# One B product moved from GpSimd to ScalarE, and two forms of instruction replaced, in a selective scan

### What does this kernel compute?

```python
deltaA = jnp.exp(delta[..., None] * A)                        # (tokens, 384 channels, n states)
dBu    = delta[..., None] * Bm[:, :, None, :] * u[..., None]  # the B product
h[t]   = deltaA[t] * h[t-1] + dBu[t]                          # the scan over 2048 tokens
y      = jnp.einsum('bldn,bln->bld', h, Cm) + u * D           # the C product, summed over the states
```

### What does the change do?

ScalarE makes seven of the eight B products of a pair and GpSimd one; ScalarE's seventh follows its sixth at the end of a pair. GpSimd's B product multiplies by a column of B that is broadcast along the 384 columns with stride zero (a tensor-tensor instruction), instead of by a scalar for each partition (a tensor-scalar instruction). VectorE's carry adds a tile of zeros in PSUM, instead of multiplying by 1.0; the zeros are written once for each block.

```diff
-ACT_PARTS = 6
+ACT_PARTS = 7
...
                     for e in range(ACT_PARTS, 8):
                         b, m = e // 2, e % 2
-                        pool.tensor_scalar(bu_t[:, i, b, :, m, :], dtu_t[:, 4 * c + b],
-                                           b_t[:, bass.ds(s * 2 + ((4 * c + b) * 2 * pairs + 2 * i + m), 1)], None,
-                                           ALU.mult).then_inc(s_prod_pool, 1)
+                        col = (4 * c + b) * 2 * pairs + 2 * (s + i) + m
+                        pool.tensor_tensor(bu_t[:, i, b, :, m, :], dtu_t[:, 4 * c + b],
+                                           b_t[:, col:col + 1].unsqueeze(2).broadcast_to([P, UNITS, D64]), ALU.mult).then_inc(s_prod_pool, 1)
...
-                                if u_ < ACT_PARTS:
+                                for e in range(ACT_PARTS * u_ // UNITS, ACT_PARTS * (u_ + 1) // UNITS):
                                     if end != "last" or i == 0:
-                                        times_b(s + 2 * i, 1 - i, c, u_)
+                                        times_b(s + 2 * i, 1 - i, c, e)
                                     elif c + 1 < NC:
-                                        times_b(0, 0, c + 1, u_)
+                                        times_b(0, 0, c + 1, e)
...
+                dve.wait_ge(s_bt, k + 1)
+                link(dve.memset(bank[:, 7, 0:UNITS], 0.0))
+
                 def carry(s, i, done):
 
                     dve.wait_ge(s_scan, s * UNITS + done)
-                    dve.tensor_scalar(state[:, bass.ds(s, 1), :].rearrange("p a (g h) -> p (a g) h", h=2),
-                                      h_slot[:, NJ * i:NJ * i + NJ, :, CK], 1.0, None, ALU.mult).then_inc(s_carry, 1)
+                    dve.tensor_tensor(state[:, bass.ds(s, 1), :].rearrange("p a (g h) -> p (a g) h", h=2),
+                                      h_slot[:, NJ * i:NJ * i + NJ, :, CK], bank[:, 7, 0:UNITS].rearrange("p (g h) -> p g h", h=2),
+                                      ALU.add).then_inc(s_carry, 1)
```

### What did one profiled run look like?

How to read it: one execution, slowest core, us unless ns; L and a number is a source line. 1 busy time by engine, 2 the same in 40 slices (tenths; PEclk the granted TensorE clock), 3 DMA queues, 4 the chain that set the end, 5 groups by cost and what they waited for, 6 DMA issues and landing times.

```text
span 3150.6 us, 42624 instructions
## 1 busy us (share of the span) xinstructions
PE 2580.6 (82%) x11706; PEld 1119.3 (36%) x11706; DVE 2372.3 (75%) x2615; ACT 2006.8 (64%) x3111; POOL 1843.6 (59%) x1033
## 2 busy tenths in 40 slices
PE   5878788887888877877777787778559998999998
PEld 2344332443333433433343343433423222222233
DVE  4599956899765988989898998885728887878621
ACT  2788845878636877788788787782222565656640
POOL 1399951799903999999999999994130000000000
PEclk9799988999998899999999999998676999999999
DMA  3312100221103000201110011002032001000000
GB/s 49 76 37 61 31 14 18 75 50 48 27 0 74 27 30 30 50 29 28 30 50 30 30 30 30 28 29 48 0 93 88 11 6 31 5 11 1 1 0 20
DMA packets 64882, 104.53 MB, mean 33 GB/s; under 512 B 15852, under 2 KB 23023, under 8 KB 64688
## 3 DMA queue, kind: packets, MB, share of 16 engines
q1 hardware_dynamic: 62320, 95.47, 11.2%
q0 software_dynamic: 2464, 7.87, 1.3%
HBM read 77.20 MB, written 16.52 MB: 30 GB/s over the span
## 4 chain that ended last, share of the span: by engine, by line
POOL 39%; PE 35%; DVE 9%; issue 9%; ACT 4%; DMA 2%; SPq 1%; DVEq 0%; ACTq 0%; POOLq 0%
POOL region L495 31%; POOL region L474 7%; PE bank L1307 6%; PE bank L1320 5%; PE bank L1336 5%; DVE region L888 3%; PE bank L1211 2%; PE bank L1178 2%; PE bank L1090 2%; PE bank L1426 2%; PE bank L1194 2%; PE bank L1377 1%; PE bank L1123 1%; DVE region L817 1%; DMA spare<-c_row 1%
## 5 line engine op out<-in xcount | busy, mean ns | idle before, releaser
L495 POOL TENSOR_TENSOR region<-region,c_row 128x1024 f32<-128x1024 f32 x576 | 1245.6, 2203 | 10.7 <-DVE region L888 10.3
L888 DVE TENSOR_TENSOR_SCAN region<-weights,state,bank 128x512 f32<-128x512 f32 x864 | 1037.9, 1270 | 154.7 <-PE bank L1194 135.1
L1178 PE MATMUL bank<-region,fold 128*64 128x512 f32 x2304 | 679.7, 672 | 328.6 <-POOL region L495 311.3
L1194 PEld LDWEIGHTS bank<-ident,region 128*128 128x128 f32 x4608 | 541.4, 151 | 542.6 <-DVE region L888 270.9
L1194 PE MATMUL bank<-ident,region 128*128 128x128 f32 x4608 | 689.1, 296 | 24.5 <-DVE region L888 11.3
L641 ACT ACTIVATE region<-scratch,spare 128x384 f32<-128x384 f32 x1152 | 690.9, 601 | 18.0 <-PE bank L1194 16.9
L969 DVE TENSOR_REDUCE max_part<-bank 128x1 f32<-128x512 f32 x768 | 478.3, 683 | 128.7 <-PE bank L1307 128.2
L665 ACT ACTIVATE weights<-scratch,a 128x512 f32<-128x512 f32 x576 | 413.3, 717 | 170.9 <-DVE region L888 169.2
L725 ACT ACTIVATE scratch<-bank 128x1024 f32<-128x1024 f32 x384 | 372.8, 1021 | 231.5 <-PE bank L1336 231.4
L665 ACT ACTIVATE weights<-spare,a 128x512 f32<-128x512 f32 x576 | 412.1, 715 | 150.2 <-DVE region L888 148.3
L474 POOL TENSOR_SCALAR region<-scratch,spare 128x384 f32<-128x384 f32 x384 | 476.9, 1263 | 5.3 <-ACT scratch L634 5.3
(11 more groups left out here) (197 smaller groups left out, 1864.8 us busy)
## 6 DMA issues: line engine op xcount, KB each, us to landing
c_row<-c_rows SPq DMA_DIRECT2D x384, 128.0 KB, 2.9
spare<-region SPq DMA_DIRECT2D x12, 384.0 KB, 6.6
scratch<-region SPq DMA_DIRECT2D x12, 384.0 KB, 6.9
delta_rows<-region SPq DMA_DIRECT2D x6, 768.0 KB, 4.1
spare<-delta_rows SPq DMA_DIRECT2D x6, 768.0 KB, 8.3
scratch<-delta_rows SPq DMA_DIRECT2D x6, 768.0 KB, 8.5
qk_parts<-scratch SPq DMA_DIRECT2D x12, 384.0 KB
qk_parts<-region SPq DMA_DIRECT2D x12, 384.0 KB
```

Of the source, the lines that this page charges most:

```text
L495: pool.tensor_tensor(group[:, :, 0:CK], group[:, :, 1:CK + 1], c_row[:, i, :].unsqueeze(1).broadcast_to([P, 2, CK]), ALU.mult).then_inc(s_ ...
L888: dve.tensor_tensor_scan(h_slot[:, NJ * i + j, half, 1:CK + 1], a_slot[:, (UNITS * i + u_) % A_SLOTS, :], bn(BU_BANK + (UNITS * i + u_) % ...
L1178: ins = pe.matmul(bank[D64 * half:D64 * half + D64, j, :], fold[:], h_slot[:, NJ * i + j, half, 0:CK], start=first, stop=last, tile_positi ...
L1194: ins = pe.transpose(bank[:, BU_BANK + (UNITS * i + u_) % BU_BANKS, b * P:(b + 1) * P], bu_t[:, i, b, u_].rearrange("p n d -> p (n d)"), i ...
```

### What were the times without the change?

| | |
|---|---|
| median of 3 runs | 3148.23 us (3146.14 to 3154.12) |
| the profiled execution | 3152.43 us, its span 3150.6 us |
| busy, share of the span | TensorE 82%, VectorE 75%, ScalarE 64%, GpSimd 59% |
| chain that ended last | GpSimd 39% (line 495 31%, line 474 7%), TensorE 35%, VectorE 9%, issue 9%, ScalarE 4% |
| C products (line 495), whole span | 576, 1245.6 us busy |
| GpSimd's B products (line 474) | 384, 476.9 us busy, mean 1263 ns |
| ScalarE's B products (line 641) | 1152, 690.9 us busy, mean 601 ns |
| scans (line 888), two groups | 864 and 288, 1037.9 and 330.0 us busy |
| carries (line 868) | 144, 165.8 us busy, mean 1151 ns |

### Faster or slower?

Change in run time: -8.7%.

The changed kernel takes 2876.81 us (median of 4 runs, 2875.9 to 2879.27) against 3148.98 us before: 0.9135 of the time, 95% interval 0.9119 to 0.9151, so 272 us less. The forecast had the direction and its reason, GpSimd's shorter sum, but 2950 us was too high, and so was the lower end of its range, 2900 us.

What follows compares the result with a forecast made beforehand. ScalarE and VectorE, at about 7.6 us a pair, were to replace GpSimd at 8.87 us as the bound; with waiting 7.8 us, so 1.05 us less for 192 pairs, 200 us, giving 2950 us, range 2900 to 3030.

Steps and rivals of the forecast that it cites:

- GpSimd's shorter sum: Scan, each pair: GpSimd sets the pace at 8.87 us and would need only 7.2 to 7.6 us after the change.
- its new form at 0.83 us: GpSimd's remaining B product in a pair: 384 columns at the C product's tensor-tensor rate, 0.83 us, at worst today's 1.24 us.
- The feared slow handling of an operand with stride zero: GpSimd's B product: if it took 3.0 us, a pair would take 9.4 us and the kernel about 3250 us.
- The carry shrank to a few tenths of a microsecond: VectorE's carry of six columns in the scan: from 1.22 us to a few tenths with the new form.
- the pair at 7.8 us: Scan: a pair takes 7.8 us after the change, 1.05 us less for each of 192 pairs, 200 us.
- the pace pass to ScalarE and VectorE at about 7.6 us: Scan: the pace moves from GpSimd at 8.87 us a pair to ScalarE and VectorE, close together at about 7.6 us.
- ScalarE was priced at 7.56 us: ScalarE in a pair: six exponentials with a product at 1.17 us and one more product of 0.54 us, 7.56 us.
- VectorE was priced at 7.6 us: VectorE in a pair: six scans at 7.34 us and a carry of a few tenths, about 7.6 us.
- The 0.2 us for waiting: Scan: engines waiting for each other and for TensorE raise a pair from about 7.6 us to 7.8 us.
- the beginnings of the chunks: Scan: the chunks' beginnings, together with the memset of the zeros three times, weigh a few us.

### Why the direction was right and the time too high

**The main cause.** GpSimd set the pace of the scan's 192 pairs before, without a gap, and its work for a pair shrank from 8.87 us (three C products 6.4, two B products 2.4) to 7.22 us (6.43 and 0.79). Over the pairs that makes some 313 us, of which 36 us are lost again, mostly at the boundaries of the chunks; the three scans together are 276 us shorter in the profiles, the kernel 272 us by the medians. With the product moved to ScalarE alone and both old forms kept, a pair took 7.66 us and the kernel 2931.6 us, 211 us less than the 3142.7 us measured beside it. With both new forms and no move, a pair took 8.00 us and the kernel 2976.3 us. With the move and the new carry but GpSimd's old product, a pair took 7.66 us and the kernel 2919.0 us. In all three the pair's length is the sum of GpSimd's own instructions.

**What the forecast had right.** It took GpSimd as the limit, priced its new form at 0.83 us by the rate of the C product (measured: 0.79 us from its start to the next, 0.85 us by itself), and so GpSimd's sum at 7.2 us at best. The feared slow handling of an operand with stride zero did not show. The carry shrank to a few tenths of a microsecond as said: 0.14 us.

**The step that failed: the pair at 7.8 us.** The forecast let the pace pass to ScalarE and VectorE at about 7.6 us and added 0.2 us for waiting on each other. The pace did not pass so: in steady stretches GpSimd has no gap after the change either, and the three engines come out level at its 7.22 us. Three terms were too large:

- ScalarE was priced at 7.56 us by one stretch of the trace before, in which an exponential with a product took 1.17 us and a product 0.54 us. After the change a product's step (from its start to the next instruction's) is 0.51 us, an exponential's 0.61 us, and the pair 7.21 us. The stretch was no outlier: over 1250 to 1800 us of the trace before, 166 of ScalarE's 252 product steps without a gap take 0.54 us or so, and only 70 take 0.51 us. With the move alone and both old forms, 378 of 388 take 0.51 us; with both new forms and no move, 137 of 287. So ScalarE takes 1.12 us for an exponential and a product, instead of 1.17, in the runs in which it makes seven products, whatever the forms; why is open.
- VectorE was priced at 7.6 us, from six scans at 7.34 us and a carry. The 7.34 us belonged to the longest such rows of the trace before, whose median is 7.14 us; after, six scans and the carry take 7.10 to 7.2 us.
- The 0.2 us for waiting came to nothing: in steady stretches GpSimd and ScalarE are busy for 150.00 us of 150, VectorE for 149.84. There a pair takes as long as the engines' own sums and no longer.

At 7.21 us instead of 7.8 the estimate would have been about 110 us lower, near 2840 us. One miss went the other way: the beginnings of the chunks were put at a few microseconds, and their boundaries give back some 32 us, as nothing has slack any more to take up a delay.

**The carry's form was misjudged as a saving.** The forecast counted it as VectorE's time alone. It is worth 13 us while GpSimd's product has the old form (2931.6 against 2919.0 us), and 181 us once it has the new one: the changed kernel with the old carry alone put back takes 3057.7 us, with pairs of 8.57 to 8.75 us where there is a carry and 7.22 us in the chunk without. The reason lies in what GpSimd runs beside it. The old carry, a tensor-scalar copy of six columns, does not end amid a C product in which it began; in the traces it ends during GpSimd's old B product (141 of 144 before the change) or when a C product is over. With the old B product it so slips in after 0.69 us (median). With the new one it begins 0.4 us into a C product and waits for its end, 1.78 us, and GpSimd then waits 1.36 us for the scans behind it. The Trainium skill, SBUF — State Buffer, section "Who interferes with whom", says that VectorE shares a pair of ports with GpSimd, that a tensor-scalar of VectorE can enter a mode that uses this pair, in which whoever issues first has it for the whole instruction and the other is fully blocked, and that an instruction of VectorE with at most one SBUF input, outside such modes, does not contend with GpSimd. The traces agree for the carry beside a C product: 1.78 us with the old form, and 0.12 to 0.14 us with a zero operand in PSUM, for all 144 carries of the changed kernel, 70 of which lie wholly amid a C product. Beside GpSimd's tensor-scalar product they differ from a block to the instruction's end, as the old carry ends amid it: before the change, 29 of 30 carries that began in the first 0.35 us of such a product, whose step is 1.21 us, ended within 0.95 us of its start. That the old carry runs in such a mode no run here shows.

**What stays open.** Which of GpSimd (7.22 us) and ScalarE (7.21 us) sets the pair's length now can't be told from this trace, and it was not separated. Both seem to be at their own shortest: with GpSimd's old product put back, where a pair took 7.66 us, ScalarE's steps without a gap have the same medians of 0.61 and 0.51 us, and with both new forms and no move GpSimd's steps are the same 0.79 and 2.14 us. An estimate from these sums is that to shorten one of the two alone would gain next to nothing. Whether the carry needs the zeros in PSUM, or the tensor-tensor form would do with zeros in SBUF, was not tried.

### What carries over to other kernels?

Where one engine is full without a gap, a change is worth what it takes off that engine's sum until the next engine's sum is reached; take the sums of the other engines from the whole spread of steps that the trace shows, not from one row: ScalarE's 0.51 us for a product stood in the trace before, in 70 of 252 steps. A margin for waiting on each other was not needed here within a chunk. Look at what a short instruction of VectorE with a long mean (six columns in 1.2 us) waits for: its price depends on the instruction that GpSimd runs beside it, so a faster form on GpSimd can make it dearer. When several engines end at the same length, expect short delays at the edges of stages, which cost nothing before, to show: here some 32 us.

### What did the hardware show that was not expected?

- GpSimd's product of 384 columns takes 0.79 to 0.85 us as a tensor-tensor instruction with an operand broadcast at stride zero, and 1.21 to 1.26 us as a tensor-scalar instruction with a scalar for each partition: the form with two tensors is the faster one.
- VectorE's carry in the tensor-scalar form ended within 0.95 us of the start of one of GpSimd's tensor-scalar products (1.21 us long) in 141 of 144 cases before the change, and not amid a C product: six columns took from 0.14 us to 5.91 us, by when they came.
